# Local attention: values, queries and keys projected together at the end of a step, VectorE's products split, masks in two halves

### What is the reference?

```python
def l2norm(t):
    return t / jnp.maximum(jnp.linalg.norm(t, axis=-1, keepdims=True), 1e-12)

def attn_layer(x, Wqkv, qs, ksc, Wo):
    q, k, v = jnp.split(x @ Wqkv, 3, -1)
    ...
    q = l2norm(q) * qs
    k = l2norm(k) * ksc
    q = q * cos * scale + rotate_half(q) * sin * scale
    k = k * cos * inv + rotate_half(k) * sin * inv
    out = local_attention(q, k, v)   # each window sees itself and the window before, masked
    out = out.transpose(0, 2, 1, 3).reshape(b, n, INNER)
    return out @ Wo

for i in range(DEPTH):
    x = attn_layer(shift_tokens(x), ...) + x
    x = ffn_layer(shift_tokens(x), ...) + x
```

### What does the change do?

The values of tile `t+3` are projected at the end of a step with its queries and keys, where those of `t+2` were projected between the transposes of the probabilities and the attention. The transposes of the probabilities come before those of the queries. VectorE divides the context and sums the queries' squares between its two products. ScalarE stores the probabilities between its two squares. The additive mask is put down by two matmuls that read 64 rows each, in place of 128, except where the number of the mask is only known in the loop. GpSimd's program is unchanged. The diff is cut to the rings, the waits and the orders of the engines; `v` now comes first among the three projections of a tile, so the counts of `proj` move.

```diff
@@ -470,14 +472,14 @@
     wide, narrow = [], []
     for j in range(GT):
         soon, after = (j + 1) % GT, (j + 1) // GT
-        wide += [("v", (j + 2) % GT, (j + 2) // GT), ("ctx", j, 0)]
+        wide += [("ctx", j, 0)]
         if j == 0:
             wide += [("y", 0, 0)]
         if j == GT - 1:
             wide += [("ff", c, 0) for c in range(3)]
         n, ahead = (j + 3) % GT, (j + 3) // GT
-        wide += [("s", soon, after), ("q", n, ahead), ("k", n, ahead)]
-        narrow += halves("qT", soon, after) + halves("pT", j) + halves("kT", soon, after) + halves("cT", j)
+        wide += [("s", soon, after), ("v", n, ahead), ("q", n, ahead), ("k", n, ahead)]
+        narrow += halves("pT", j) + halves("qT", soon, after) + halves("kT", soon, after) + halves("cT", j)
         narrow += [("o", j, 0)] + [[("ln", 0, 0)], [("ln", 1, 0)], halves("xn", 0), []][j]
     assert len(wide) % WIDE_SLOTS == 0 and len(narrow) % 2 == 0
     return wide, narrow
...
@@ -540,13 +542,13 @@
         return Signal(sem(f"f_{name}"), per_group, early)
 
 
-    proj = signal("proj", 3 * GT, 8)
+    proj = signal("proj", 3 * GT, 9)
     qkT_ps = signal("qkT_ps", 4 * GT, 4)
     s_ps, pT_ps, ctx_ps = signal("s_ps", GT, 1), signal("pT_ps", 2 * GT), signal("ctx_ps", GT)
     cT_ps, o_ps = signal("cT_ps", 2 * GT), signal("o_ps", GT)
     ln_ps, xn_ps, ff_ps, y_ps = signal("ln_ps", 2, 2), signal("xn_ps", 2, 2), signal("ff_ps", 3, 3), signal("y_ps", 1, 2)
 
-    squared, v_sb = signal("squared", 2 * GT, 4), signal("v_sb", GT, 2)
+    squared, v_sb = signal("squared", 2 * GT, 4), signal("v_sb", GT, 3)
     qkT_sb = signal("qkT_sb", 4 * GT, 4)
     exp_sb, pT_sb, cT_sb = signal("exp_sb", GT), signal("pT_sb", 2 * GT), signal("cT_sb", 2 * GT)
     xnT_sb, gelu_sb = signal("xnT_sb", 2, 2), signal("gelu_sb", 3, 3)
...
@@ -682,15 +684,11 @@
             load_shrink(sp, layer)
         copy_values(sp, turn, 2)
         if g == NG - 1:
-            for u in range(2):
-                proj.wait(sp, turn, 3 * (GT - 1) + u)
+            for u in (2, 0, 1):
+                proj.wait(sp, turn, 3 * (GT - 1) + (u + 1) % 3)
                 settle(sp)
                 load_projection(sp, u, (layer + 1) % DEPTH)
         copy_values(sp, turn, 3)
-        if g == NG - 1:
-            proj.wait(sp, turn, 3 * (GT - 1) + 2)
-            settle(sp)
-            load_projection(sp, 2, (layer + 1) % DEPTH)
         copy_values(sp, turn + 1, 0)
         if g == 0:
             ff_ps.wait(sp, turn, 2)
...
@@ -778,14 +776,20 @@
                 last = pe.transpose(narrow_bank(use)[:, c * P:(c + 1) * P], src, ident[:])
             last.then_inc(qkT_ps.sem, 1)
 
-    def scores(pe, turn, j, mask):
+    def scores(pe, turn, j, which):
+
 
         wait_room(pe, turn, ("s", j))
         dst = wide_slot(("s", j))
         qkT_sb.wait(pe, turn, 4 * j + 3)
+        settle(pe)
         for h2 in range(2):
-            pe.matmul(dst[:, 512 * h2:512 * h2 + 512], identb[:], mask, start=True, stop=False,
-                      skip_group_check=True)
+            rows = slice(DH * h2, DH * h2 + DH)
+            if not isinstance(which, int):
+                rows = slice(0, P)
+            pe.matmul(dst[:, 512 * h2:512 * h2 + 512], sel[rows, :],
+                      masks[rows, at(which), :].rearrange("p a n -> p (a n)"),
+                      start=True, stop=False, skip_group_check=True)
         for hp in range(HP):
             for w in range(NW):
                 for h2 in range(2):
...
@@ -875,12 +879,8 @@
         done = nth * LOADS + 1
         for j in range(GT):
             soon, after = (j + 1) % GT, turn + (j + 1) // GT
+            transpose_probabilities(pe, turn, j)
             transpose_qk(pe, after, soon, 0)
-            transpose_probabilities(pe, turn, j)
-            if j == 2:
-                pe.wait_ge(wq_ld[2], (layer + (g + 1) // NG) * 16 + done * 16)
-                settle(pe)
-            project(pe, turn + (j + 2) // GT, (j + 2) % GT, "v")
             attend(pe, turn, j)
             transpose_qk(pe, after, soon, 1)
             if j == 0:
...
@@ -896,9 +896,7 @@
                     wait_room(pe, turn, ("ff", c))
                     grow(pe, turn, c)
             transpose_context(pe, turn, j)
-            mask = masks[:, 1, :] if j < GT - 1 else \
-                masks[:, at(((g + 1) % NG + (NG - 1)) // NG), :].rearrange("p a n -> p (a n)")
-            scores(pe, after, soon, mask)
+            scores(pe, after, soon, 1 if j < GT - 1 else ((g + 1) % NG + (NG - 1)) // NG)
             if j == 0:
                 pe.wait_ge(wo_ld, (layer + done) * 16)
                 settle(pe)
...
@@ -913,16 +911,16 @@
             n, ahead = (j + 3) % GT, turn + (j + 3) // GT
             if j == 1:
                 xs_sb.wait(pe, ahead, 0)
-            for u, what in enumerate("qk"):
+            for what in "vqk":
                 if j == 1:
-                    pe.wait_ge(wq_ld[u], (layer + (g + 1) // NG) * 16 + done * 16)
+                    pe.wait_ge(wq_ld["qkv".index(what)], (layer + (g + 1) // NG) * 16 + done * 16)
                     settle(pe)
                 project(pe, ahead, n, what)
 
     def tensor_rest(pe):
 
         shifted.wait(pe, end, 0)
-        v_sb.wait(pe, end, 1)
+        v_sb.wait(pe, end, 2)
         qkT_sb.wait(pe, end, 3)
         x1.wait(pe, end, -1)
         pe.wait_ge(w2_ld, (nth + 1) * LOADS * 48)
...
@@ -991,13 +990,13 @@
         shift(act, turn, group, xf, xf_moved, xf_sb)
 
     def square_of(act, turn, j, u):
-        proj.wait(act, turn, 3 * j + u)
+        proj.wait(act, turn, 3 * j + 1 + u)
         sums.wait(act, turn, 2 * j + u - 2)
         act.activation(sq[u][:].rearrange("p a b -> p (a b)"), wide_slot(("qk"[u], j)), ACT.Square) \
             .then_inc(squared.sem, 1)
 
     def store_v(act, turn, j):
-        proj.wait(act, turn, 3 * j + 2)
+        proj.wait(act, turn, 3 * j)
         v_copied(act, turn, j)
         act.activation(vtok[j % 2][:].rearrange("p a b -> p (a b)"), wide_slot(("v", j)), ACT.Copy) \
             .then_inc(v_sb.sem, 1)
...
@@ -1057,14 +1056,14 @@
         for j in range(GT):
             soon, after = (j + 1) % GT, turn + (j + 1) // GT
             n, ahead = (j + 2) % GT, turn + (j + 2) // GT
+            last, third = (j + 3) % GT, turn + (j + 3) // GT
             exponentials(act, turn, j)
-            for u in range(2):
-                square_of(act, ahead, n, u)
+            square_of(act, ahead, n, 0)
             if j == GT - 1:
                 store_normed(act, turn, layer_of_ff(step))
+            store_probabilities(act, turn, j)
+            square_of(act, ahead, n, 1)
             store_transposed(act, after, soon, 0)
-            store_probabilities(act, turn, j)
-            store_v(act, ahead, n)
             if j == 1:
                 shift_into_projection(act, turn + 1, (g + 1) % NG)
             store_transposed(act, after, soon, 1)
...
@@ -1074,6 +1073,7 @@
                 for c in range(3):
                     gelu(act, turn, layer_of_ff(step), c)
             store_context(act, turn, j)
+            store_v(act, third, last)
 
     def v_copied(eng, turn, j):
 
...
@@ -1143,7 +1143,7 @@
     def products(v, turn, j, u):
 
         tab_sb.wait(v, turn, j)
-        proj.wait(v, turn, 3 * j + u)
+        proj.wait(v, turn, 3 * j + 1 + u)
         rotated.wait(v, turn, 2 * j + u - 2)
         squared.wait(v, turn, 2 * j + u)
         src = wide_slot(("qk"[u], j)).rearrange("p (h c) -> p h c", c=DH)
...
@@ -1232,10 +1232,10 @@
             soon, after = (j + 1) % GT, turn + (j + 1) // GT
             n, ahead = (j + 2) % GT, turn + (j + 2) // GT
             sum_up(v, turn, j)
-            for u in range(2):
-                products(v, ahead, n, u)
+            products(v, ahead, n, 0)
+            divide(v, turn, j)
             norms(v, ahead, n, 0)
-            divide(v, turn, j)
+            products(v, ahead, n, 1)
             norms(v, ahead, n, 1)
             if j == 0:
                 add_ff(v, turn, group_of_y(step), layer_of_y(step), turn)
...
@@ -1893,13 +1893,17 @@
     i = np.arange(P) % WIN
     key = np.arange(2 * WIN)[None, :] - WIN
     masked = (key > i[:, None]) | (key < i[:, None] - WIN)
-    general = np.where(masked, NEG, 0.0)
-    first = np.where(masked | ((np.arange(P)[:, None] < WIN) & (key < 0)), NEG, 0.0)
+    every = (np.arange(P) % DH < WIN)[:, None]
+    general = np.where(every & masked, NEG, 0.0)
+    first = np.where(every, general, np.where(key < 0, NEG, 0.0))
     masks = np.stack([first, general], 1)
+
+    query = np.arange(P)[None, :]
+    sel = (i[:, None] == query % WIN) & (every | (query < WIN))
     decay = np.tile(np.concatenate([base, base]) ** (P / (WIN // 2)), 2)[:, None]
     return {
         "tabs": tabs, "masks": masks.astype(np.float32), "decay": decay.astype(np.float32),
-        "ident": np.eye(P, dtype=np.float32),
+        "ident": np.eye(P, dtype=np.float32), "sel": sel.astype(np.float32),
     }
 
 
```

(25 more changed lines are left out.)

### Where does the old version spend its time?

How to read it: one execution, slowest core, us unless ns; L and a number is a source line. 1 busy time by engine, 2 the same in 40 slices (tenths; PEclk the granted TensorE clock), 3 DMA queues, 4 the chain that set the end, 5 groups by cost and what they waited for, 6 DMA issues and landing times. The chain is left out here.

```text
span 6120.7 us, 192502 instructions
## 1 busy us (share of the span) xinstructions
PE 5271.9 (86%) x74748; PEld 3741.6 (61%) x74748; DVE 4318.1 (71%) x5879; ACT 3676.7 (60%) x6911; POOL 3447.1 (56%) x1966
## 2 busy tenths in 40 slices
PE   3788888888888859999999999987888888888888
PEld 1455555555555547777777777765555555555555
DVE  4666666666666568888888888886666666666665
ACT  2455555555555447777777777764555555555554
POOL 0777877877877721021020120117887787787776
PEclk8899999999999979999999999998999999999999
DMA  0222222222222200000000000002222222222222
GB/s 28 64 58 71 61 64 61 71 58 67 61 71 55 63 12 3 1 3 3 1 3 3 1 3 1 1 26 63 60 66 57 73 59 64 61 71 61 65 60 64
DMA packets 192483, 265.53 MB, mean 43 GB/s; under 512 B 55570, under 2 KB 83256, under 8 KB 191416
## 3 DMA queue, kind: packets, MB, share of 16 engines
q1 hardware_dynamic: 191672, 253.24, 16.2%
HBM read 46.53 MB, written 1.05 MB: 8 GB/s over the span
## 5 line engine op out<-in xcount | busy, mean ns | idle before, releaser
L1293 POOL TENSOR_TENSOR f_qk<-f_prod 128x1024 f32<-128x1024 f32 x392 | 921.1, 2371 | 644.4 <-DVE f_prod L1150 644.3
L1303 POOL TENSOR_TENSOR f_stat<-f_stat,minus_half 128x16 f32<-128x16 f32 x392 | 1149.0, 2931 | 71.9 <-POOL f_stat L1300 71.9
L766 PE MATMUL ps<-f_wqkv,f_xs 128*128 128x512 f32 x2368 | 1105.6, 604 | 22.7 <-ACT f_xs L979 16.3
L1150 DVE TENSOR_TENSOR f_prod<-ps,f_tab 128x2048 f32<-128x2048 f32 x392 | 880.0, 2286 | 334.3 <-POOL f_tab L1277 287.4
L1778 DVE TENSOR_REDUCE b_mx<-ps 128x1 f32<-128x512 f32 x1028 | 684.9, 687 | 189.3 <-PE ps L1507 183.1
L1654 ACT ACTIVATE b_p_hi<-ps 128x512 fp32r<-128x512 f32 x1024 | 614.4, 601 | 282.0 <-PE ps L1515 270.1
L1307 POOL TENSOR_TENSOR f_qk<-f_qk,f_stat 128x1024 f32<-128x1024 f32 x392 | 746.0, 1903 | 65.6 <-issue 65.6
L1857 POOL TENSOR_TENSOR b_both<-b_qkv 128x1024 f32<-128x1024 f32 x36 | 68.3, 1896 | 1240.5 <-ACT b_qkv L1639 1240.5
L1773 DVE TENSOR_TENSOR b_p_lo<-ps,b_p_hi 128x512 fp32r<-128x512 f32 x1024 | 684.1, 682 | 55.1 <-ACT b_p_hi L1654 50.5
L1515 PE MATMUL ps<-ident,b_pr 128*128 128x128 f32 x4096 | 637.1, 278 | 87.3 <-DVE b_p_lo L1773 65.2
L1671 ACT ACTIVATE b_pr<-ps,b_nm 128x512 f32<-128x512 f32 x1024 | 699.5, 689 | 0.0
(11 more groups left out here) (194 smaller groups left out, 10052.5 us busy)
## 6 DMA issues: line engine op xcount, KB each, us to landing
f_vbd<-f_vtok SPq DMA_DIRECT2D x1176, 128.0 KB
f_vbd<-f_vtok SPq DMA_DIRECT2D x784, 64.0 KB
f_wqkv<-in_Wqkv SPq DMA_DIRECT2D x42, 512.0 KB, 3.8
f_wo<-in_Wo SPq DMA_DIRECT2D x14, 512.0 KB, 4.1
f_w<-in_W SPq DMA_DIRECT2D x14, 341.0 KB
f_tabs<-in_tabs SPq DMA_DIRECT2D x2, 2048.0 KB
f_w<-in_W SPq DMA_DIRECT2D x28, 64.0 KB
b_w<-in_b_Wkv SPq DMA_DIRECT2D x18, 64.0 KB, 2.1
```

The lines of the kernel that those rows point to most:

```text
L766: last = pe.matmul(dst[:, 512 * half:512 * half + 512], xs[:, j * P:(j + 1) * P], w, start=True, stop=True)
L1150: v.tensor_tensor(prod[u][:], src.unsqueeze(2).broadcast_to([P, H, 2, DH]), tab[j % 2][:, u].unsqueeze(1).broadcast_to([P, H, 2, DH]), ALU ...
L1293: pool.tensor_tensor(qk[j % 2][u][:].rearrange("p h (s c) -> p h s c", s=2), plain, swapped, ALU.add) \
L1303: pool.tensor_tensor(st, st, minus_half[:, 0:H], ALU.pow).then_inc(rinv.sem, 1)
```

### What were the times without the change?

| | us |
|---|---|
| time, median of 3 runs | 6122.76 |
| lowest and highest | 6122.12 to 6125.7 |
| the profiled execution, its own time | 6122.47 |
| its span | 6120.7 |
| busy: TensorE, VectorE, ScalarE, GpSimd | 5271.9, 4318.1, 3676.7, 3447.1 |
| GpSimd idle before L1293 (`rotate`), released by VectorE's product L1150 | 644.4 |
| VectorE idle before L1150 (`products`), and of that released by GpSimd's table L1277 | 334.3, 287.4 |
| stretch 300 to 1900 us: TensorE idle before L807 (transposes of the probabilities), released by ScalarE L1013 | 52.5 |
| same stretch: TensorE idle before L778 (transposes of queries and keys), released by ScalarE L1045 | 33.0 |

### What was predicted before the run?

The prediction took a loop between GpSimd and VectorE, not TensorE, to bound the local-attention stacks. Its 2.4 us a pass over 4 steps and 48 turns gave 6123 + 461 = 6584, say 6590 us, range 6510 to 6660.

### Did it help?

The kernel now needs 8.6% more time.

The change makes the kernel slower: 6653.5 us (6647.33 to 6657.06) against 6123.15 us before (medians of four runs of each), a ratio of 1.0864 (95% interval 1.0846 to 1.0883), so 530 us more. The profiled execution spans 6649.7 us. The busy times of GpSimd (3450.8 us), VectorE (4323.8) and ScalarE (3628.0) have hardly moved; what grew is waiting.

A forecast was written before the change was run, and what follows sets the result against it.

The forecast's parts named there:

- this loop: In the two local-attention stacks, table, VectorE's products and GpSimd's rotations and normalisations set the pace; starts 19.03 us apart before.
- gains of TensorE at its transposes: TensorE and ScalarE gain from fewer waits at the transposes, but off the GpSimd-VectorE loop; no size given.
- The prediction's way to the other side: TensorE's transpose stalls pace the step; removing 52.5 and 33.0 us in 1600 us saves 5%, about 5920 us; faster 0.06.
- The size of one pass: GpSimd-VectorE loop: division 1.22, norms 1.21, second product 2.29, less first rotation 2.34, adds 2.4 us, to 21.4 us.
- The sum: Both local-attention stacks: 2.4 us a pass over 4 steps and 48 turns, 461 us on top of 6123 us.
- the growth matmul that waits for the keys' slot: Feed-forward step: second growth matmul needs the keys' PSUM slot, freed later; 1.5 us a turn, 72 us, upper side only.

### Why was the prediction right on direction and range, and which terms were off?

**The main cause.** GpSimd and VectorE hand work to each other in a ring once per step: GpSimd's table, VectorE's first rotary product, and back to GpSimd, which rotates, normalises and makes the next table. The change put the division and one set of norms between VectorE's two products, and GpSimd's second rotation waits for the second product. A turn has four steps, one for each tile; in the three that do not follow the feed-forward each grew by 2.1 us, the third and fourth from about 19.0 to about 21.1 us. With VectorE's order alone put back the kernel took 6407.93 us instead of 6653.5 us: 4.0 of the 8.6 points (percent of the time before) that the kernel lost, the largest single share. With VectorE's new order kept, but GpSimd's table made first in its step, it took 6382.32 us: the loop does close through the table.

**Which engine sets the pace.** The prediction held that this loop, and not the busier TensorE, bounds the stacks, and that gains of TensorE at its transposes lie off the path. That was right for three steps of the four, where the price of the lengthened loop could be read step by step. In the step after the feed-forward the kernel waits elsewhere (below). The prediction's way to the other side, 5920 us if TensorE no longer stalled at its transposes, did not come about because the stalls stayed: before, TensorE was idle for 52.5 us ahead of the probabilities' transposes and for 33.0 us ahead of those of queries and keys, in sum 85.5 us in 1600 us, and after for 84.8 us:

```profile
L776 PE MATMUL ps<-ident,f_qk 128*128 128x128 f32 x1136 | 165.9, 293 | 43.6 <-ACT f_pT L1026 24.6 <-POOL f_qk L1307 18.2
...
L811 PE MATMUL ps<-ident,f_pr 128*128 128x128 f32 x568 | 79.4, 285 | 41.2 <-ACT f_pr L1020 31.3 <-issue 6.4
```

The half masks took 0.39 us a pair against 0.59 us where the clock was granted 1.00, but 0.61 us where it was 0.50; no run shows what they alone do to the time.

**The size of one pass.** The forecast was 2.4 us a pass, division, norms and second product less the rotation that they hide; measured are 2.1 us. The four instructions of VectorE overlap at their ends: from the start of the first product to the start of the second are 4.47 us (1078.42 to 1082.89), where the durations of the first three sum to 4.72 us.

**The sum.** The prediction multiplied its 2.4 us by all four steps and 48 turns, 461 us, and came to 6590 us in a range of 6510 to 6660. The measured 6653.5 us is inside, near the upper end, but the terms are not those of the forecast, and that the sum came out is partly luck. The three steps of the body lost 153 us in the first stack and 162 us in the second, together 315 us, less than the 346 us that three quarters of the forecast make. The step after the feed-forward lost 198 us in both stacks, where the forecast had 115 us and up to 72 us more for the growth matmul that waits for the keys' slot. That wait was there (30.0 us in 1600 us of the trace), but it was not what held the step: with VectorE's order put back it vanished and the step still took 25.27 us, against 25.19 us. So the loop cost that step nothing of its own: VectorE's order put back was worth 246 us, about half of the 461 us, and the rest of the 530 us came from what the change does elsewhere, which the prediction had put at nothing.

**What the prediction overlooked.** It gave the moved projection and ScalarE's new order no cost; it spoke only of what they gain off the loop. They reach the loop through VectorE's first product, which comes behind the sum of the exponentials. ScalarE now waits for the projected values, stores them and loads its function table ahead of the exponentials: 3.5 us late after the feed-forward. Once in four turns the store itself also waits for the value copies, which the DMA queue then starts behind a load of weights, and that step took 28.19 us in place of about 21. With VectorE's order put back and the values stored behind the exponentials the kernel took 6298.22 us, ratio 1.0276: another 1.9 points. The remaining 2.8 points sit mostly in the step after the feed-forward (23.03 us against 20.85 us). There VectorE's first product waits for the queries' square, which comes behind the store and the queries' projection: 1.44 us in most turns and 4.4 to 5.1 us with late copies, by an estimate from these waits as much as the step is longer. In the kernel before the store came last, behind the squares and the probabilities. With both squares also moved ahead of the probabilities, but still behind the store, the third and fourth steps were as short as before (19.12 and 19.06 us), the step after the feed-forward lengthened to 24.15 us, and the kernel took 6322.5 us. So this last part is read from traces and not shown by a run: none put the store back into its old place.

**The parts of the change do not add up.** VectorE's new order in the kernel before, without anything else, took 7212.22 us. There the context takes the PSUM slot (its place in the accumulator memory) of the queries, so the attention waited for the first product and came into the loop (99.0 us of TensorE's waiting in 1600 us). The new order of the slots, part of the same change, takes the context off the queries' slot; in the kernel after the attention was idle for 32.5 us in 1600 us, and the product ended none of it.

### What carries over to other kernels?

Where two engines idle behind each other at the same place in every step, write down the ring of hand-overs and its length; a reorder on one of them is priced by what comes to stand inside the ring, whatever the busy shares say. Then follow each in-order queue that the reorder also touches to the ring: an instruction that waits, put ahead of one that was ready, delays all behind it, a table load included. And read a slot ring of PSUM as a list of waits: moving one use changes whom every later use waits for.

### What was unexpected in the hardware?

TensorE's granted clock is lower in the kernel after, 0.929 in the mean of the execution against 0.973. These are windows of the kernel after: length, busy time of TensorE, its weight loads, VectorE, ScalarE and GpSimd, granted clock, share of the DMA engines and GB/s.

```profile
1079.00:1081.90 2.90, 0.00 (x0) 0.00 (x0) 2.90 (x3) 0.84 (x3) 0.91 (x1) 0.61 0.71 179
1081.98:1083.90 1.92, 1.92 (x10) 1.59 (x10) 1.92 (x2) 0.60 (x1) 1.37 (x1) 0.50 0.71 177
1083.90:1086.00 2.10, 2.10 (x119) 1.66 (x121) 2.10 (x2) 0.60 (x1) 0.57 (x1) 0.50 0.12 33
1089.50:1094.80 5.30, 5.30 (x14) 2.11 (x12) 1.22 (x1) 3.23 (x5) 4.95 (x4) 1.00 0.00 0
...
1106.35:1109.40 3.05, 3.05 (x5) 1.18 (x6) 1.73 (x2) 0.00 (x0) 2.66 (x3) 0.60 0.54 134
```

TensorE had no matmul from 1079.00 to 1081.90 while it waited for the division. The clock was granted at 0.50, the lower level of 1.2 GHz, for the transposes and scores behind it, and was back at 1.00, 2.4 GHz, in the projections. Eight transposes of the context took 1.97 us there, against 1.09 us in the same step of the kernel before, where all four steps of the turn were granted 1.00. The growth matmuls behind their wait, from 1106.35 in the last row, were granted 0.60, and their group shows it:

```profile
L867 PE MATMUL ps<-f_xnT,f_w 128*128 128x512 f32 x68 | 48.0, 796 | 30.1 <-DVE f_prod L1150 30.0
```

One takes 796 ns in the mean, against 593 ns before. The Trainium skill ("Perfetto Trace Analysis", Matmul Optimizations) says that the matmul engine "dynamically scales power based on utilization"; these rows fit that as far as the clock goes, 0.50 behind 2.90 us without a matmul and 1.00 in the run of projections; power no row shows. So the matmuls behind such a wait take longer. What that adds to the kernel's time no run separates: with VectorE's order put back the growth matmuls did not wait for the product and took 678 ns in the mean, and the step after the feed-forward was as long as with the wait (25.27 and 25.19 us).
